# A fused two-block network on one core: reordering the steps where two stages meet, with two PSUM banks for the up products

## The chip, the cores and the metric

The kernel runs on one core of a Trainium2 chip. The metric is the device time of one execution in microseconds. A core has five instruction streams that run in order, each on its own, and meet through semaphores: TensorE (PE in the profile, with its weight loads as PEld), VectorE (DVE), ScalarE (ACT), GpSimd (POOL) and SyncE (SP, which here only starts transfers).

## The reference

Four batches of 1024 tokens with 128 channels pass through two blocks. Each block normalises, scales and shifts, applies a mixer, adds it back with a gate, and does the same again with a feed-forward part.

```python
# block 0, mixer: a state-space convolution; feed-forward: two layers of this
def _layer(x, ...):
    q, k, v = split(shift_token(x) @ wqkv)
    q, k = l2norm(q) * qs, l2norm(k) * ksc
    q, k = rotary_xpos(q, k)
    x = x + local_attention(q, k, v) @ wo
    a, g = split(layernorm(shift_token(x)) @ w1 + b1)
    return x + (a * gelu(g)) @ w2 + b2

# block 1, mixer: attention without a token-by-token product
sK = softmax(K^T); tran_V = einsum('bldh,blhe->blde', sK, V)
out = einsum('blhd,blde->blhe', softmax(Q), tran_V)

# block 1, feed-forward: a product, a butterfly, gelu, a butterfly, a product
h = gelu(butterfly(x @ W_exp + b_exp) + up_bias)
y = butterfly(h) @ W_con + b_con + down_bias
```

The two butterflies are linear, so the kernel multiplies them into the weights `wu` and `wd` once, on POOL, and the last stage is then two products with a gelu between.

## The kernel before

After the state-space mixer come six stages in a row: attention 0, FFN 0, attention 1, FFN 1, the linear stage (block 1's mixer) and the butterfly stage (block 1's feed-forward). An attention stage works through 32 tiles of 128 tokens, the other four through 8 groups of 512 tokens.

**Pipelines.** Every stage is, on each engine, a `Pipeline`: a list of pairs of a lag and a function. Step n calls, in the order of the list, each function for the tile or group n minus its lag, where that exists. So one engine works on several groups at a time, and the order of the list is the engine's order. The middle steps run as a hardware loop; the first `first` steps and the last ones are written out.

**Seams.** `in_turn` strings the stages together. Where stage a ends and stage b begins, a string of `MEET` says in which order a's draining steps (`a`) and b's leading steps (`b`, counted from step -1) are written out, the same on all four engines. What is left of b's leading steps follows behind.

**Attention.** For tile t, PE forms queries and keys (`qk`, L711 and L712) in banks 0 and 1, ACT squares them (L804), DVE sums (L848, L850), ACT takes a logarithm and an exponential for the inverse norm (`rnorm`, L809 and L812), DVE refines that (L856 to L860), adds an older tile's result (`residual`, L880), applies the norm (`normed`, L866) and thereby frees the banks for `qk` of tile t+1, and multiplies by cosines (L875); POOL adds the sines (L896, L903). PE turns the result (L725) and forms scores (L741); the softmax follows on DVE (L886) and ACT (L823), and PE and ACT turn the weights (L749, L817) and the output (L770, L829). ACT's list is `turned_q`, `turned_k`, `squares`, `turned_o`, `turned_p`, `rnorm`, `values`, `exponentials`. A function of ACT needs its table: the kernel names a table set by hand at L367 and, at tile 0 of each attention stage, at L801 (`natural_log_exp_and_others`, which holds Ln and Exp). Every other table load is put in when the program is built, directly ahead of an ACTIVATE whose function the set in hand does not have.

**FFN.** Three pairs of up products (L973, L974), three gelus on ACT (L1013), three products on DVE (`hidden`, L1043), a down product (L983), a residual (L1049) and, in FFN 1, the gate of the block (`coupled`, L1055).

**Linear stage.** PE turns group m (`pe_turn`, L922, one step ahead), DVE takes statistics (`dve_stats`, L935 to L944), POOL the inverse deviation (L948), ACT centres (L1244), PE turns back (L929), ACT scales (L1238), PE forms q, k and v (`qkv`, L1212 and L1213). DVE takes maxima and subtracts them (`maxima`, L1267, L1273, which signals `c_sub`), ACT copies the values (L1250, `c_v`) and takes exponentials (L1252), DVE sums (L1278), and DVE and POOL form products (L1184, L1302, L1335); PE sums those of POOL (`summed`, L1226) and DVE adds the result (L1309).

**Butterfly stage.** The same statistics; DVE centres (L954), PE turns back, ACT scales (`scaled`, L1397), PE forms four up products (`up`, L1362) into banks 2 to 5, ACT takes four gelus (`gelus`, L1390), PE forms the down product in bank 6 (L1370), DVE applies the gate (`gated`, L1413, L1416), PE turns the output in bank 7 (L1379), ACT copies it (L1402) and SP stores it.

Of the kernel before, what the change touches and what calls it, by code (L numbers as in the profile page):

```python
# [13 lines left out]
P = 128  # L14
# [99 lines left out]
def build(nc, a, out):  # L114
    with ExitStack() as ctx:
# [530 lines left out]
        class Pipeline:  # L646

            def __init__(self, eng, steps, stages, first, rounds, unroll):
                self.eng, self.steps, self.stages = eng, steps, stages
                self.first, self.rounds, self.unroll = first, rounds, unroll  # L650
                self.after = first + unroll * rounds

            def step(self, n, parity=None):
                for lag, f in self.stages:
                    if parity is not None:
                        f(n - lag, (parity - lag) % self.unroll)
                    elif 0 <= n - lag < self.steps:
                        f(n - lag, (n - lag) % self.unroll)
# [8 lines left out]

        MEET = ("abababab", "ababab", "abababab", "ababab", "abbabab")

        def in_turn(parts):  # L670

            for n in range(-1, parts[0].first):
                parts[0].step(n)
            for a, b, order in zip(parts, parts[1:], MEET):
                a.loop()
                drain, lead = a.after, -1
                for which in order:
                    if which == "a":
# [515 lines left out]
        def pe_linear(pe):  # L1194
# [34 lines left out]

            return Pipeline(pe, GROUPS, ((0, down_weights), (0, lambda m, p: pe_turn_back(pe, Q0, m, p)), (0, qkv), (1, summed(0)), (1, summed(1)), (-1, lambda m, p: pe_turn(pe, Q0, m, p, taken)), (1, summed(2)), (1, summed(3))), 3, 2, 2)  # L1230

        def act_linear(act):
# [25 lines left out]

            return Pipeline(act, GROUPS, ((0, down_weights), (1, exponentials), (0, centered), (0, scaled)), 3, 2, 2)

        def dve_linear(dve):
# [48 lines left out]

            return Pipeline(dve, GROUPS, ((1, maxima), (0, lambda m, p: dve_stats(dve, Q0, m, p)), (1, sums), (2, residual), (1, products)), 3, 2, 2)

        def pool_linear(pool):
# [25 lines left out]

            return Pipeline(pool, GROUPS, ((0, shifts), (1, products)), 3, 2, 2)  # L1340

# [7 lines left out]
        def pe_butterfly(pe):  # L1349
# [3 lines left out]
            def up(m, par):  # L1353
                if once(m, 0):
                    pe.wait_ge(s.wd, 2)
                    pe.wait_ge(s.c_sub, GROUPS * 2)
                    pe.wait_ge(s.c_v, GROUPS)
                    pe.wait_ge(s.c_kv, GROUPS * BY_POOL)
                within(pe, s.g_h, Q1, m + 1)
                for j in range(4):  # L1360
                    within(pe, s.d_g, 0, m * 4 + (j - 3))
                    pe.matmul(PS[:, 2 + j, :], wu[:, j * P:(j + 1) * P], HFG[:, par, :], start=True, stop=True).then_inc(s.d_up, 1)  # L1362

            def down(m, par):
                within(pe, s.d_g, 0, m * 4 + 4)
                within(pe, s.d_y, 0, m)
                if once(m, 0):
                    pe.wait_ge(s.c_x3, GROUPS)
                for j in range(4):
                    x = pe.matmul(PS[:, 6, :], wd[:, j, :], GD[:, par, j, :], start=(j == 0), stop=(j == 3))  # L1370
                x.then_inc(s.d_dn, 1)

            def turn_out(m, par):
                if once(m, 0):
                    pe.wait_ge(s.c_t, GROUPS * 2)
                within(pe, s.d_x4, 0, m + 1)
                within(pe, s.d_o, 0, m)
                for i in range(4):
                    x = pe.transpose(PS[:, 7, i * P:(i + 1) * P], XF[:, par, i * P:(i + 1) * P], ident[:, :])  # L1379
                x.then_inc(s.d_ot, 1)  # L1380

            return Pipeline(pe, GROUPS, ((3, turn_out), (1, up), (2, down), (0, lambda m, p: pe_turn_back(pe, Q1, m, p)),
                                              (-1, lambda m, p: pe_turn(pe, Q1, m, p, taken))), 4, 1, 2)

        def act_butterfly(act):
            def gelus(m, par):
                for j in range(4):
                    within(act, s.d_up, 0, m * 4 + j + 1)
                    within(act, s.d_dn, 0, m - 1)
                    act.activation(GD[:, par, j, :], PS[:, 2 + j, :], ACT.Gelu, bias=bcol[:, j:j + 1]).then_inc(s.d_g, 1)  # L1390

# [7 lines left out]
            def outputs(m, par):  # L1399
                within(act, s.d_ot, 0, m + 1)  # L1400
                within(act, stored[par], 0, (m >> 1) * 16)
                act.activation(OB[:, par, :, :], PS[:, 7, :].rearrange("p (i d) -> p i d", i=4), ACT.Copy).then_inc(s.d_o, 1)  # L1402

            return Pipeline(act, GROUPS, ((3, outputs), (1, gelus), (0, scaled)), 5, 1, 2)

        def dve_butterfly(dve):
            def gated(m, par):
# [4 lines left out]
                within(dve, s.d_x4, 0, m)  # L1412
                dve.tensor_scalar(YD, PS[:, 6, :], bcol[:, 4:5], gcol[:, 1, 1, cols(batch(m, 1), 1)], ALU.add, ALU.mult).then_inc(s.d_y, 1)  # L1413
                within(dve, s.d_y, 0, m + 1)
# [125 lines left out]
```

## Time and profile before

| what | value |
|---|---|
| median of three runs | 1110.36 us (1107.91 to 1110.46) |
| profiled execution, its own time | 1109.63 us |
| its span, first to last instruction | 1107.8 us |
| PE busy | 928.5 us (84%) |
| DVE busy | 750.0 us (68%) |
| POOL busy | 616.2 us (56%) |
| ACT busy | 584.7 us (53%) |
| mean granted TensorE clock | 0.936 of full speed |

The profiled execution lies 1.8 us outside its span and 0.7 us under the median. Times in rows count from the start of the span. The attention stages fill about 102 to 418 us and 475 to 794 us, FFN 0 ends near 490 us, FFN 1 near 882 us, the linear stage runs to about 1028 us and the butterfly stage to the end. A busy share is an average over stages with different limits, so each seam has to be read by itself in the timeline.

### The profile page before, as it was taken

The page shows a single profiled execution, that of the slowest core. Times are in us where ns is not written, and L with a number is a line of the kernel's source. Part 1 is how long each engine was busy: PE and PEld are TensorE (multiplying, and loading weights), DVE is VectorE, ACT ScalarE, POOL GpSimd, SP SyncE. Part 2 cuts the span into 40 slices and gives each one's busy share as a digit, 9 for nine tenths or more (in the row PEclk, how much of TensorE's full clock was granted, in tenths as well). Part 3 has the DMA queues.
Part 4 walks back from the last instruction along what each step waited for, and adds up shares of the span by engine and source line. Part 5 has one row for each costly group of instructions (what it writes and reads, how often), then busy time and mean ns, then how long its engine had stood idle before and what let it go on. Part 6 is the DMA issues. An engine that isn't in the chain of part 4 may idle for free.

```text
span 1107.8 us, 22718 instructions
## 1 busy us (share of the span) xinstructions
PE 928.5 (84%) x7813; PEld 632.2 (57%) x7813; DVE 750.0 (68%) x1593; ACT 584.7 (53%) x1337; POOL 616.2 (56%) x363
## 2 busy tenths in 40 slices
PE   2885799999999879979999999997888565763887
PEld 2673377777777654435777777775543254552443
DVE  3685677777777645556777777775466399996442
ACT  2826477777777642236777777775322222121443
POOL 1110676667766645867666666664657078875210
PEclk9995799999999999989999999999899878886999
DMA  8001111111111102212112111211111000000011
GB/s 241 1 1 28 59 42 39 37 44 39 36 36 44 24 19 99 80 31 69 37 38 47 37 36 36 48 34 30 39 57 67 10 9 20 9 1 0 10 29 38
DMA packets 40469, 44.41 MB, mean 40 GB/s; under 512 B 12179, under 2 KB 27486, under 8 KB 40030
## 3 DMA queue, kind: packets, MB, share of 16 engines
q1 hardware_dynamic: 38140, 43.46, 14.4%
q8 instruction: 29, 0.48, 0.2%
q10 hardware_dynamic: 2274, 0.26, 0.2%
q14 instruction: 26, 0.21, 0.1%
HBM read 18.27 MB, written 2.10 MB: 18 GB/s over the span
## 4 chain that ended last, share of the span: by engine, by line
PE 64%; DVE 17%; issue 7%; POOL 5%; ACT 4%; DMA 1%; DVEq 1%; ACTq 1%; POOLq 0%; SPq 0%
PE PS L711 6%; PE PS L716 6%; PE PS L741 6%; PE PS L762 6%; PE PS L776 5%; PE PS L712 5%; PE PS L749 5%; PE PS L725 5%; PE PS L770 3%; PE PS L973 3%; PE PS L1362 3%; PE PS L1370 2%; PE PS L974 2%; POOL arena L1335 2%; DVE PS L1302 2%
## 5 line engine op out<-in xcount | busy, mean ns | idle before, releaser
L896 POOL TENSOR_TENSOR arena<-arena,ropes 128x1024 f32<-128x1024 f32 x64 | 214.2, 3347 | 202.7 <-DVE arena L866 196.1
L903 POOL TENSOR_TENSOR arena<-arena 128x1024 f32<-128x1024 f32 x64 | 151.2, 2362 | 7.3 <-issue 2.4
L823 ACT ACTIVATE arena<-PS,mxs 128x128 f32<-128x128 f32 x512 | 138.6, 391 | 0.3 <-DVE mxs L886 0.3
L848 DVE TENSOR_REDUCE floor<-arena 128x16 f32<-128x1024 f32 x64 | 78.1, 1220 | 87.7 <-ACT arena L804 87.7
L948 POOL TENSOR_TENSOR rsg<-mvg,mhalf 128x4 f32<-128x4 f32 x32 | 32.4, 1012 | 144.9 <-DVE mvg L944 144.1
L804 ACT ACTIVATE arena<-PS 128x1024 f32<-128x1024 f32 x64 | 65.7, 1026 | 82.9 <-PE PS L712 82.9
L1013 ACT ACTIVATE arena<-PS,b1c 128x512 f32<-128x512 f32 (+1 forms) x48 | 32.9, 686 | 110.7 <-PE PS L974 110.7
L886 DVE TENSOR_REDUCE mxs<-PS 128x8 f32<-128x1024 f32 x64 | 78.3, 1224 | 17.8 <-PE PS L741 14.0
L875 DVE TENSOR_TENSOR arena<-arena,ropes 128x1024 f32<-128x1024 f32 x64 | 82.6, 1290 | 11.4 <-DVE arena L866 10.7
L711 PE MATMUL PS<-wqkv,arena 128*128 128x512 f32 x128 | 74.8, 667 | 17.0 <-DVE arena L866 13.2
L776 PEld LDWEIGHTS PS<-arena,wo 128*128 128x128 f32 x512 | 68.6, 196 | 32.7 <-issue 29.0
L1335 POOL TENSOR_TENSOR arena<-arena 128x1024 f32<-128x1024 f32 x32 | 67.5, 2141 | 23.9 <-DVE arena L1291 13.9
L749 PEld LDWEIGHTS PS<-ident,arena 128*128 128x128 f32 x512 | 61.1, 143 | 34.1 <-issue 34.1
L866 DVE TENSOR_TENSOR arena<-PS,nrm 128x1024 f32<-128x1024 f32 x64 | 78.3, 1223 | 0.3
L762 PE MATMUL PS<-arena 128*64 128x65 f32 x2048 | 73.8, 224 | 1.9 <-DVE XB L880 1.9
L725 PE MATMUL PS<-ident,arena 128*128 128x128 f32 x512 | 67.6, 276 | 7.1 <-POOL arena L903 7.1
L762 PEld LDWEIGHTS PS<-arena 128*64 128x64 f32 x2048 | 65.8, 137 | 12.6 <-issue 12.6
L716 PE MATMUL PS<-wqkv,arena 128*128 128x512 f32 x128 | 72.8, 651 | 0.0
L741 PE MATMUL PS<-arena 64*64 64x128 f32 x2048 | 72.7, 281 | 0.0
L776 PE MATMUL PS<-arena,wo 128*128 128x128 f32 x512 | 69.6, 280 | 2.7 <-ACT arena L829 2.7
L749 PE MATMUL PS<-ident,arena 128*128 128x128 f32 x512 | 67.9, 277 | 2.9 <-ACT arena L791 2.9
L712 PE MATMUL PS<-wqkv,arena 128*128 128x512 f32 x128 | 69.1, 623 | 0.0
(210 smaller groups left out, 1928.2 us busy)
## 6 DMA issues: line engine op xcount, KB each, us to landing
arena<-arena SPq DMA_DIRECT2D x128, 130.0 KB, 2.3
arena<-in_L_ffn_up_weights SPq DMA_DIRECT2D x9, 512.0 KB, 3.8
arena<-in_L_ffn_down_weights SPq DMA_DIRECT2D x9, 512.0 KB, 3.8
arena<-XA SPq DMA_DIRECT2D x128, 32.0 KB, 1.9
arena<-in_L_attn_x SPq DMA_DIRECT2D x2, 1024.0 KB, 6.6
arena<-XB SPq DMA_DIRECT2D x8, 256.0 KB, 2.2
out_x<-arena SPq DMA_DIRECT2D x8, 256.0 KB, 2.3
wqkv<-in_L_ffn_wqkv SPq DMA_DIRECT2D x2, 768.0 KB, 4.6
```

Source lines behind the costliest of these rows:

```text
L711: pe.matmul(PS[:, 0, :], HC[:, par, :], wqkv[:, 0:INNER], start=True, stop=True)
L712: pe.matmul(PS[:, 1, :], HC[:, par, :], wqkv[:, INNER:2 * INNER], start=True, stop=True).then_inc(s.qk, 1)
L716: pe.matmul(PS[:, 6, :], HC[:, par, :], wqkv[:, 2 * INNER:3 * INNER], start=True, stop=True).then_inc(s.v, 1)
L725: x = pe.transpose(PS[:, 2 + j, hp * P:(hp + 1) * P], QR[:, j, 2 * hp:2 * hp + 2, :], ident[:, :])
L741: x = pe.matmul(PS[o:o + WIN, 4 + w, hp * P:(hp + 1) * P], QH[rows, par % 2, hp, w * WIN:w * WIN + WIN], k, start=False, stop=(hp == PAIRS ...
L749: x = pe.transpose(PS[:, 2 + k // PAIRS, (k % PAIRS) * P:(k % PAIRS + 1) * P], EX[:, par % 2, k, :], ident[:, :])
L762: x = pe.matmul(PS[WIN * w:WIN * w + WIN, 6 + h // 4, (h % 4) * (DH + 1):(h % 4 + 1) * (DH + 1)], PTs[:, w * PAIRS + h // 2, (h % 2 ^ w) * ...
L776: x = pe.matmul(PS[:, 7, 0:P], wo[:, hp, :], OT[:, par % 2, hp, :], start=(hp == 0), stop=(hp == PAIRS - 1))
L823: x = act.activation(EX[:, par % 2, k, :], PS[:, 4 + k // PAIRS, (k % PAIRS) * P:(k % PAIRS + 1) * P], ACT.Exp, bias=mxs[:, k:k + 1])
L896: pool.tensor_tensor(QS, QN[:, par % 2], tab, ALU.mult).then_inc(s.qk_s, 1)
L903: pool.tensor_tensor(QR.rearrange(halves, x=2), QC.rearrange(halves, x=2), QS.rearrange(halves, x=2)[:, :, ::-1, :], ALU.add).then_inc(s.q ...
L1335: pool.tensor_tensor(QT[:, i, :, :].rearrange("p d (h e) -> p d h e", e=HD1), QKE[:, par, i, 0:D].rearrange("p (h d) -> p d h", d=HD1).uns ...
```

## The change

Three things are edited. The strings of `MEET` become words, and a leading step of b can be named by a part (`early`, `mid`, `late`), in which case only those functions of the step are called that carry the name; the count of leading steps moves on after a whole step or after `late`. Attention 0 into FFN 0 and attention 1 into FFN 1 keep their order. FFN 0 into attention 1 goes from `a b a b a b` to `a b b a a b`. FFN 1 into linear goes from `a b a b a b` to `a b:early a b:mid a b:late b`. Linear into butterfly goes from `a b b a b a b` to `a b b b a b a b`, and on PE to `a b b b b a a b`. In the butterfly stage the up products go to two banks in turn (4 and 5), the down product to bank 2, the output to bank 3, and the waits that guard those banks move with them.

```diff
-            def step(self, n, parity=None):
-                for lag, f in self.stages:
+            def step(self, n, parity=None, part=None):
+                for lag, f, *named in self.stages:
+                    if part is not None and part not in named:
+                        continue
                     if parity is not None:
                         f(n - lag, (parity - lag) % self.unroll)
                     elif 0 <= n - lag < self.steps:
...
-        MEET = ("abababab", "ababab", "abababab", "ababab", "abbabab")
+        MEET = ("a b a b a b a b", "a b b a a b", "a b a b a b a b", "a b b:early a b:mid a b:late b", "a b b b a b a b")
...
                 drain, lead = a.after, -1
-                for which in order:
+                for which in (b.meets or order).split():
                     if which == "a":
                         a.step(drain)
                         drain += 1
                     elif lead < b.first:
-                        b.step(lead)
-                        lead += 1
+                        part = which[2:] or None
+                        b.step(lead, part=part)
+                        lead += part is None or part == "late"
...
-            return Pipeline(pe, GROUPS, ((0, down_weights), (0, lambda m, p: pe_turn_back(pe, Q0, m, p)), (0, qkv), (1, summed(0)), (1, summed(1)), (-1, lambda m, p: pe_turn(pe, Q0, m, p, taken)), (1, summed(2)), (1, summed(3))), 3, 2, 2)
+            return Pipeline(pe, GROUPS, ((0, down_weights, "mid"), (0, lambda m, p: pe_turn_back(pe, Q0, m, p), "mid"), (0, qkv, "late"), (1, summed(0), "late"), (1, summed(1), "late"),
+                                         (-1, lambda m, p: pe_turn(pe, Q0, m, p, taken), "late"), (1, summed(2), "late"), (1, summed(3), "late")), 3, 2, 2)
...
-            return Pipeline(act, GROUPS, ((0, down_weights), (1, exponentials), (0, centered), (0, scaled)), 3, 2, 2)
+            return Pipeline(act, GROUPS, ((0, down_weights, "early"), (1, exponentials, "early"), (0, centered, "early"), (0, scaled, "mid")), 3, 2, 2)
...
                 if once(m, 0):
                     pe.wait_ge(s.wd, 2)
                     pe.wait_ge(s.c_sub, GROUPS * 2)
-                    pe.wait_ge(s.c_v, GROUPS)
-                    pe.wait_ge(s.c_kv, GROUPS * BY_POOL)
                 within(pe, s.g_h, Q1, m + 1)
                 for j in range(4):
-                    within(pe, s.d_g, 0, m * 4 + (j - 3))
-                    pe.matmul(PS[:, 2 + j, :], wu[:, j * P:(j + 1) * P], HFG[:, par, :], start=True, stop=True).then_inc(s.d_up, 1)
+                    within(pe, s.d_g, 0, m * 4 + (j - 1))
+                    pe.matmul(PS[:, 4 + j % 2, :], wu[:, j * P:(j + 1) * P], HFG[:, par, :], start=True, stop=True).then_inc(s.d_up, 1)
...
             return Pipeline(pe, GROUPS, ((3, turn_out), (1, up), (2, down), (0, lambda m, p: pe_turn_back(pe, Q1, m, p)),
-                                              (-1, lambda m, p: pe_turn(pe, Q1, m, p, taken))), 4, 1, 2)
+                                              (-1, lambda m, p: pe_turn(pe, Q1, m, p, taken))), 4, 1, 2, meets="a b b b b a a b")
```

The functions of the linear stage on DVE and POOL are all named `early`.

## Rows read from the trace of the kernel before

**Rows 1.** Engine busy time in a stretch of attention 1 (columns: engine busy, instructions)

```profile
600.00:734.00 134.00, 134.00 (x1562) 97.56 (x1562) 103.49 (x174) 101.72 (x250) 91.30 (x32) 1.00 0.16 38
```

**Rows 2.** Timeline of one tile in attention 1 (start, length, engine, line, idle before)

```profile
642.26 1.12 PE L711 MATMUL PS<-wqkv,arena 128*128 128x512 f32 x2
...
644.28 1.02 ACT L804 ACTIVATE arena<-PS 128x1024 f32<-128x1024 f32 x1 [1.01 <-PE PS L712]
...
646.09 1.02 ACT L817 ACTIVATE arena<-PS 128x1024 f32<-128x1024 f32 x1
646.99 0.22 ACT L809 ACTIVATE nrm<-nrm 128x16 f32<-128x16 f32 x1
...
649.25 0.29 DVE L880 TENSOR_TENSOR XB<-PS,XA 128x128 f32 x1 [0.52 <-PE PS L776]
...
650.79 1.12 PE L711 MATMUL PS<-wqkv,arena 128*128 128x512 f32 x2
```

**Rows 3.** Timeline where FFN 0 meets attention 1

```profile
474.94 0.68 ACT L1013 ACTIVATE arena<-PS,b1c 85x512 f32<-85x512 f32 x1 [1.15 <-PE PS L974]
...
479.35 0.75 DVE L1049 SCALAR_TENSOR_TENSOR XA<-PS,lgc,XB 128x512 f32<-128x512 f32 x1 [2.94 <-PE PS L983]
...
483.50 1.28 ACT L801 ACT_TABLE_LOAD   x1
...
484.31 2.84 PE L983 MATMUL PS<-arena,w 128*128 128x512 f32 x6
484.79 1.02 ACT L804 ACTIVATE arena<-PS 128x1024 f32<-128x1024 f32 x1
...
487.57 0.22 ACT L812 ACTIVATE nrm<-nrm 128x16 f32<-128x16 f32 x1
...
489.76 1.23 DVE L875 TENSOR_TENSOR arena<-arena,ropes 128x1024 f32<-128x1024 f32 x1
...
489.82 1.10 PE L711 MATMUL PS<-wqkv,arena 128*128 128x512 f32 x2 [2.66 <-DVE arena L866]
```

**Rows 4.** Timeline where FFN 1 meets the linear stage

```profile
865.57 0.75 DVE L1043 SCALAR_TENSOR_TENSOR arena<-PS,b1c,arena 85x512 f32<-85x512 f32 x1 [1.77 <-ACT arena L1013]
...
878.41 2.74 PE L983 MATMUL PS<-arena,w 128*128 128x512 f32 x6
...
882.64 1.28 DVE L1267 TENSOR_REDUCE arena<-PS 128x64 f32<-128x512 f32 x2
```

**Rows 5.** Timeline where the linear stage meets the butterfly stage

```profile
1002.36 0.89 DVE L935 BATCH_NORM_STATS2 stg<-PS 128x6 f32<-128x128 f32 x4 [6.40 <-PE PS L922]
...
1006.42 1.28 DVE L1267 TENSOR_REDUCE arena<-PS 128x64 f32<-128x512 f32 x2
...
1007.45 1.06 PE L922 MATMUL PS<-ident,arena 128*128 128x128 f32 x4
...
1009.06 1.06 ACT L1252 ACTIVATE arena<-arena 128x1024 f32<-128x1024 f32 x1 [0.33 <-DVE arena L1273]
1010.13 1.28 ACT L1390 ACT_TABLE_LOAD   x1
...
1018.03 8.42 POOL L1335 TENSOR_TENSOR arena<-arena 128x1024 f32<-128x1024 f32 x4 [4.42 <-issue]
...
1020.31 1.94 PE L1226 MATMUL PS<-ident,arena 128*128 128x128 f32 x8 [11.80 <-POOL arena L1335]
```

**Rows 6.** Timeline of the butterfly stage's first groups

```profile
1026.60 1.07 PE L1226 MATMUL PS<-ident,arena 128*128 128x128 f32 x8 [1.02 <-POOL arena L1335]
...
1027.50 3.60 PE L1362 MATMUL PS<-arena,wu 128*128 128x512 f32 x8
...
1028.56 0.69 ACT L1390 ACTIVATE arena<-PS,bcol 128x512 f32<-128x512 f32 x1 [17.15 <-PE PS L1362]
...
1032.54 3.70 PE L1362 MATMUL PS<-arena,wu 128*128 128x512 f32 x8 [0.57 <-ACT arena L1397]
...
1041.96 3.60 PE L1362 MATMUL PS<-arena,wu 128*128 128x512 f32 x8
```

More of the change, by code:

```diff
@@ L646, in build, with __init__ @@
         class Pipeline:
-            def __init__(self, eng, steps, stages, first, rounds, unroll):
+            def __init__(self, eng, steps, stages, first, rounds, unroll, meets=None):
+                self.meets = meets
                 self.eng, self.steps, self.stages = eng, steps, stages
@@ L1309, in residual @@
                 dve.scalar_tensor_tensor(X1[:, cols(m * BANK, BANK)], PS[:, 6, :], gcol[:, 1, 0, b], XB[:, cols(gtok(m), BANK)], ALU.mult, ALU.add).then_inc(s.c_x3, 1)
-            return Pipeline(dve, GROUPS, ((1, maxima), (0, lambda m, p: dve_stats(dve, Q0, m, p)), (1, sums), (2, residual), (1, products)), 3, 2, 2)
+            return Pipeline(dve, GROUPS, ((1, maxima, "early"), (0, lambda m, p: dve_stats(dve, Q0, m, p), "early"), (1, sums, "early"), (2, residual, "early"), (1, products, "early")), 3, 2, 2)
         def pool_linear(pool):
@@ L1338, in products @@
                                        ALU.mult).then_inc(s.c_qt, 1)
-            return Pipeline(pool, GROUPS, ((0, shifts), (1, products)), 3, 2, 2)
+            return Pipeline(pool, GROUPS, ((0, shifts, "early"), (1, products, "early")), 3, 2, 2)
         cut5, cut6 = Cut(cut4.at), Cut(cut.at)
@@ L1367, in down @@
                 if once(m, 0):
-                    pe.wait_ge(s.c_x3, GROUPS)
+                    pe.wait_ge(s.c_v, GROUPS - 1)
+                    pe.wait_ge(s.c_kv, (GROUPS - 1) * BY_POOL)
                 for j in range(4):
-                    x = pe.matmul(PS[:, 6, :], wd[:, j, :], GD[:, par, j, :], start=(j == 0), stop=(j == 3))
+                    x = pe.matmul(PS[:, 2, :], wd[:, j, :], GD[:, par, j, :], start=(j == 0), stop=(j == 3))
                 x.then_inc(s.d_dn, 1)
@@ L1374, in turn_out @@
                 if once(m, 0):
-                    pe.wait_ge(s.c_t, GROUPS * 2)
+                    pe.wait_ge(s.c_v, GROUPS)
+                    pe.wait_ge(s.c_kv, GROUPS * BY_POOL)
                 within(pe, s.d_x4, 0, m + 1)
@@ L1378, in turn_out @@
                 for i in range(4):
-                    x = pe.transpose(PS[:, 7, i * P:(i + 1) * P], XF[:, par, i * P:(i + 1) * P], ident[:, :])
+                    x = pe.transpose(PS[:, 3, i * P:(i + 1) * P], XF[:, par, i * P:(i + 1) * P], ident[:, :])
                 x.then_inc(s.d_ot, 1)
             return Pipeline(pe, GROUPS, ((3, turn_out), (1, up), (2, down), (0, lambda m, p: pe_turn_back(pe, Q1, m, p)),
-                                              (-1, lambda m, p: pe_turn(pe, Q1, m, p, taken))), 4, 1, 2)
+                                              (-1, lambda m, p: pe_turn(pe, Q1, m, p, taken))), 4, 1, 2, meets="a b b b b a a b")
         def act_butterfly(act):
@@ L1389, in gelus @@
                     within(act, s.d_dn, 0, m - 1)
-                    act.activation(GD[:, par, j, :], PS[:, 2 + j, :], ACT.Gelu, bias=bcol[:, j:j + 1]).then_inc(s.d_g, 1)
+                    act.activation(GD[:, par, j, :], PS[:, 4 + j % 2, :], ACT.Gelu, bias=bcol[:, j:j + 1]).then_inc(s.d_g, 1)
             def scaled(m, par):
@@ L1401, in outputs @@
                 within(act, stored[par], 0, (m >> 1) * 16)
-                act.activation(OB[:, par, :, :], PS[:, 7, :].rearrange("p (i d) -> p i d", i=4), ACT.Copy).then_inc(s.d_o, 1)
+                act.activation(OB[:, par, :, :], PS[:, 3, :].rearrange("p (i d) -> p i d", i=4), ACT.Copy).then_inc(s.d_o, 1)
             return Pipeline(act, GROUPS, ((3, outputs), (1, gelus), (0, scaled)), 5, 1, 2)
@@ L1412, in gated @@
                 within(dve, s.d_x4, 0, m)
-                dve.tensor_scalar(YD, PS[:, 6, :], bcol[:, 4:5], gcol[:, 1, 1, cols(batch(m, 1), 1)], ALU.add, ALU.mult).then_inc(s.d_y, 1)
+                dve.tensor_scalar(YD, PS[:, 2, :], bcol[:, 4:5], gcol[:, 1, 1, cols(batch(m, 1), 1)], ALU.add, ALU.mult).then_inc(s.d_y, 1)
                 within(dve, s.d_y, 0, m + 1)
```

## The prediction

> **What bounds the kernel now.** I read the engine shares of the page first, then the busy time of each engine in a stretch of attention 1, then the timeline of one tile, and then the three seams that change. In attention 1 PE is busy for 134.00 of 134.00 us, ACT for 101.72 [rows 1]. From one tile's `qk` to the next, 642.26 to 650.79, pass 8.53 us [rows 2]. So PE bounds the stage, and ACT has 8.53 x (134.00 - 101.72) / 134.00 = 2.05 us free in each tile. The seams are bounded otherwise: one chain runs through all engines and PE waits. Ahead of the last sums of the linear stage PE stands idle for 11.80 us [rows 5]; this is the hole that the early butterfly groups could fill.
>
> **FFN 0 into attention 1: the order.** Step 0 of attention 1 now stands ahead of FFN 0's step 8. On ACT this puts `squares(0)` and `rnorm(0)` ahead of the three gelus of group 7. The hand-written load of the joint Ln and Exp set stands in `squares` of tile 0 only. Gelu then evicts that set, and nobody names it again. Square is needed next, then Ln, then Exp, for tile 1 and every later one. A load put in by the builder serves the function that it stands ahead of; the builder goes function by function, and the first sets of its list for Ln and for Exp are different ones. So from tile 1 on I expect two loads in every tile, ahead of L809 and ahead of L812, 62 in 31 tiles. No row of before shows an automatic load for Ln, so both ends stay open: none after the first, or two in each tile.
>
> **What a load costs.** It took 1.28 us, with the next ACTIVATE 0.01 us behind it (483.50 to 484.79) [rows 3], and another began as the exponential ended (1009.06 + 1.06, 1010.13) [rows 5]; I take 1.30 us. The Trainium skill (ScalarE: Activation LUTs, What ACT_TABLE_LOAD costs) adds a drain of about 1.38 us to each switch. Neither side of these loads shows it, so the trace disagrees.
>
> **A tile with two loads.** Two loads, 2.60 us, exceed ACT's free 2.05, so the least a tile can lose is 0.55 us; the most is the whole 2.60. I take the chain that closes on itself through `qk`. From `qk` to Square 2.02 (642.26 to 644.28). From Square to the end of `turned_p` 2.83 (646.09 + 1.02) [rows 2]; up to there Ln's load can't start, since ACT runs in order. Then load 1.30, Ln 0.22 [rows 2], load 1.30, Exp 0.22. From the end of Exp to the next `qk`, over the refinement and `normed`, 2.03 (487.79 to 489.82) [rows 3], and about 0.20 for the older tile's residual (0.29) [rows 2] that stands between. The sum is 10.12 us, 1.59 more than 8.53. DVE's maxima, which hold up the refinement now, fall under the loads. PE is then idle for 1.6 us a tile; work that it does in the shadow stays there. In tiles 1 to 3 Ln's load falls into a wait for DVE, as there is no `turned_p` yet or only one; I take 1.0 each. 28 x 1.59 + 3.0 = 47.5 us.
>
> **The seam itself.** The joint load can start when the gelu at 474.94 has ended, 475.62, and Square(0) at 476.93, where it was at 484.79: 7.86 earlier. Tile 0's cosines then end at 490.99 - 7.86 = 483.13 and only then does DVE take FFN 0's residual that stood at 479.35. From there to the last down product passed 4.96 (479.35 to 484.31), so it starts near 488.1, and `qk(1)` follows 2.6 behind, at 490.7 instead of 489.82 [rows 3]: +0.9, between 0 and +2. Gelu's own load hides under DVE's work on tile 0. POOL's queue keeps its order: attention has nothing on POOL before step 1. SP's queue is not touched; the transfers of the next FFN's weights wait for FFN 0's last residual, which is due behind the down product as now.
>
> **FFN 1 into the linear stage.** The words say that statistics go inside the FFN's end; the code does not do that. At the three named places the count still stands at -1, where only functions with lag -1 exist, and that is PE's `pe_turn`, which is `late`. `early` and `mid` are empty. So everything of step 0 comes after the whole FFN, and `pe_turn(0)` moves behind the last down product. That product can start when `hidden` ends, 865.57 + 0.75 = 866.3, instead of 878.41. DVE was free for the maxima 4.23 us behind its start (882.64) [rows 4]; now it takes the statistics there, at 870.6, 4.3 later than now, when they follow `hidden` at 866.3. `qkv(0)` ended at about 878.1, just ahead of `pe_turn(1)` and the down product; 4.3 later is 882.4, and the maxima, which waited for DVE until 882.64, start at 882.5 to 882.8. The down product filled a wait before, and the statistics wait for it now: the two cancel. I take 0, from -1 to +1. SP's third transfer into `HSG` waits for `pe_turn(0)` and so moves too, some 13 us, but its reader stands more than 15 us behind.
>
> **Linear into butterfly.** DVE now does statistics and centring of group 1 ahead of the linear stage's maxima(7). They need `pe_turn(1)`, done at 1007.45 + 1.06 = 1008.5, and take, with POOL's step, 4.06 us (1002.36 to 1006.42); the maxima start at 1012.6 instead of 1006.42. The differences are ready 2.6 us after that, 1015.3. `up(0)` waits for them (banks 4 and 5), and on PE the rest of steps 1 and 2 is queued behind. On ACT four gelus and `scaled(1)` now stand ahead of exponentials(7). From `up(0)` to the end of `scaled(1)` passed 5.04 us (1027.50 to 1032.54) [rows 6]. PE comes out of 6.8 idle us, and after 11.80 idle us eight transposes took 1.94 instead of 1.07 [rows 5, 6], the lower clock level, which adds up to 3.4; I take 7. Then a copy, a load back to Exp (1.30) and the exponential (1.06), 2.6 together: it ends at 1024.9 instead of 1010.12. DVE's sums and POOL's products wait for just that. POOL's last product ended 16.33 us behind the exponential (1018.03 + 8.42), so now at 1041.2.
>
> On PE `summed(7)` stands behind step 2, whose `pe_turn_back(2)` needs centring of group 2; that needs POOL's inverse deviation, queued behind POOL's products. So the later part of the 4.06 (2.4), two turns (1.06 at the lower level, half at the higher, so 1.5), 32 transposes in `summed(7)` (4.3 at 1.07 for eight, 7.8 at 1.94 [rows 5, 6]; I take 5.5) and an output turn (0.5) follow: `up(2)` at 1051.1 instead of 1041.96 [rows 6]. `up(0)`, `up(1)` and `down(0)`, three times 3.6 less their overlaps or 10.3 us of PE work, are then already done and the hole is filled, but the chain that made the hole has grown by 14.8 us. Net +9.1, between +5.5 and +13. The third load, back to gelu, is in ACT's idle time.
>
> **Two banks.** The third up product now waits for the first gelu, which ends 1.06 + 0.69 = 1.75 us after `up` starts (1027.50, 1028.56) [rows 6]; two of the four products take half of 3.60, less a little overlap, so the bank comes free at about the moment when it is wanted, and a hand-off is left, 0.1 to 0.3 in each of six later groups: +1.2, between 0 and 2.5. The other moved banks cost nothing: their waits (`c_v`, `c_kv`) are for work done long before.
>
> **Sum.** 47.5 + 0.9 + 0 + 9.1 + 1.2 = 58.7 us on the profiled execution's 1109.63 (span 1107.8 and 1.8 around it; 0.7 under the median): 1168.3 us.
>
> **Rivals.** *One joint load* (0.08): the load ahead of tile 1's Ln brings the joint set and no more follow. It falls into ACT's wait for DVE, PE bounds the stage as now, and 0.9 + 9.1 + 1.2 = 11.2 remain: 1121 us. The Trainium skill (ScalarE activation tables: per-element evaluation and per-set limits, Table sets in the compiler and the runtime) describes such a placement, by the longest run. For it speaks that such a set exists (L801 names it); against it, that a load goes by the one function behind it.
>
> *Each switch also drains* (0.02): 1.38 us more on 62 loads that already exceed the slack, 86 us: 1254 us. Against it: 0.01 us on either side of the loads [rows 3, 5]. This is what the skill's page on the load would give.
>
> *Faster, the hole is filled for free* (0.03): the joint set as above, and `up(0)`, `up(1)` and `down(0)`, 10.3 us, run in PE's idle 11.80 us [rows 5] without delaying exponentials(7): 1109.6 - 10.3 + 0.9 + 1.2 = 1101 us. It decides by whether exponentials(7) ends before about 1012; for that DVE would have to deliver the differences before centring group 1, which its order forbids.
>
> That `early` and `mid` are empty is part of the forecast; if they acted, the FFN 1 seam might gain its 4.3 us of later statistics, and the time, 1164, stays inside the range.
>
> **How the numbers follow.** The forecast has 0.87. Its low end is 28 x 1.3 + 2.5 - 1 + 5.5 + 0 = 43 (1153), its high end 28 x 1.9 + 4 + 2 + 1 + 13 + 2.5 = 76 (1185). The bounds of the tile, 0.55 and 2.60, reach further, so I widen to 1148 and 1190. 0.3%, 3.3 us, is about what a measurement of this kernel can tell from no change. Faster 0.03, same 0.02 (a mix of the last rival with a seam that costs), slower 0.95.
>
> **What would show it.** Right: 62 more loads at L809 and L812, 28 tiles about 10.1 us apart, ACT and not PE full in attention 1; attention 0 unchanged; maxima of the linear stage within 1 us of its FFN's end as now; the last linear exponential 15 us later relative to the statistics of butterfly group 0. Wrong: one load in the stage and tiles still 8.5 us apart, or loads hidden in ACT's waits with tiles near 9.1.

## The result and the profile after

The changed kernel takes 1167.63 us (median of four executions, 1167.46 to 1170.09), the kernel before 1109.80 beside it. The ratio over all executions is 1.0529 (1.0521 for the medians), its 95% interval 1.051 to 1.0549. The forecast was 1168.3. The total fits, but two of its terms were wrong by more than ten microseconds, in opposite directions. The profiled execution took 1170.09 us, the longest of the four, with a span of 1168.3 against 1107.8; so the landmarks below add up to 60.5 us, where the medians differ by 57.8. One later execution, 1856.83 us in the run that names the table set again, stands far outside the rest and is left out of that run's ratio.

From the page, PE's busy time (share of the span, instructions) and ACT's busy tenths in 40 slices:

```profile
PE 934.7 (80%) x7813; PEld 632.8 (54%) x7813; DVE 752.7 (64%) x1593; ACT 667.3 (57%) x1402; POOL 616.9 (53%) x363
...
ACT  2735677777777432479888888887422232213142
```

PE does what it did (928.5 us before). ACT is at 8 tenths through the slices of attention 1, where the kernel before has 7; over the span it is busy 667.3 us instead of 584.7. The groups of ACT's table loads (count, busy time, mean in ns, idle time ahead):

```profile
L813 ACT ACT_TABLE_LOAD x31 | 39.8, 1283 | 0.6
L816 ACT ACT_TABLE_LOAD x31 | 39.8, 1283 | 2.7
```

Before, there were 7 loads in all. Now L813 (Ln) and L816 (Exp) have 31 each, 79.6 us together; three more stand at the two seams. The busy times in a stretch of attention 1 of the same length, with the columns, of [rows 1]:

```profile
660.00:794.00 134.00, 110.47 (x1278) 79.81 (x1280) 84.37 (x141) 115.44 (x232) 72.28 (x26) 0.99 0.14 32
```

PE is no longer full, and ACT has risen from 101.72 to 115.44 us. Here is where the 60.5 us of the span arose. Lines of the changed kernel stand 3 to 5 further down than before (L711 is now L715). The starts are read from the timelines of both kernels; the last column is the difference of the one before it.

| Landmark | before | after | later by | added there |
|---|---|---|---|---|
| qk(1) of attention 1 | 489.82 | 490.97 | 1.15 | +1.2 |
| qk(4) | 514.74 | 518.30 | 3.56 | +2.4 |
| qk(31) | 744.37 | 800.26 | 55.89 | +52.3 |
| first up product of FFN 1 | 782.18 | 842.26 | 60.08 | +4.2 |
| end of the last `hidden` of FFN 1 | 866.32 | 928.13 | 61.81 | +1.7 |
| maxima(0) of the linear stage | 882.64 | 933.68 | 51.04 | -10.8 |
| butterfly statistics(0) | 1002.36 | 1053.39 | 51.03 | 0.0 |
| up(2) of the butterfly | 1041.96 | 1101.32 | 59.36 | +8.3 |
| end | 1107.8 | 1168.3 | 60.5 | +1.1 |

The timeline of the seam where FFN 0 meets attention 1 (start, length, engine, line, idle before), which answers to [rows 3]:

```profile
480.12 1.28 ACT L1017 ACT_TABLE_LOAD   x1
...
490.97 1.02 PE L715 MATMUL PS<-wqkv,arena 128*128 128x512 f32 x2
...
493.93 1.28 ACT L813 ACT_TABLE_LOAD   x1
...
495.65 1.28 ACT L816 ACT_TABLE_LOAD   x1
```

The joint set had been loaded for tile 0 ahead of these rows, at 475.81; gelu's set evicts it at 480.12, and tile 1 already loads for Ln (493.93) and for Exp (495.65). One later tile, which answers to [rows 2]:

```profile
779.55 1.13 PE L715 MATMUL PS<-wqkv,arena 128*128 128x512 f32 x2
...
781.57 1.02 ACT L808 ACTIVATE arena<-PS 128x1024 f32<-128x1024 f32 x1 [0.84 <-PE PS L716]
...
783.45 1.02 ACT L821 ACTIVATE arena<-PS 128x1024 f32<-128x1024 f32 x1
...
784.49 1.28 ACT L813 ACT_TABLE_LOAD   x1
...
785.78 0.22 ACT L813 ACTIVATE nrm<-nrm 128x16 f32<-128x16 f32 x1
...
786.11 1.28 ACT L816 ACT_TABLE_LOAD   x1
...
787.40 0.22 ACT L816 ACTIVATE nrm<-nrm 128x16 f32<-128x16 f32 x1
...
788.43 0.29 DVE L884 TENSOR_TENSOR XB<-PS,XA 128x128 f32 x1 [0.19 <-issue]
...
788.64 1.22 DVE L870 TENSOR_TENSOR arena<-PS,nrm 128x1024 f32<-128x1024 f32 x1
...
788.87 1.15 PE L766 MATMUL PS<-arena 128*64 128x65 f32 x32 [1.85 <-DVE XB L884]
...
789.95 1.12 PE L715 MATMUL PS<-wqkv,arena 128*128 128x512 f32 x2
```

From `qk` to `qk` pass 10.40 us instead of 8.53. ACT is the chain from Square (781.57) to Exp (787.40 + 0.22); then DVE refines, adds the older tile's residual (L884) and normalises (L870), and only behind that come `pv` (L766) and the next `qk`.

The seam into the linear stage, which answers to [rows 4]:

```profile
916.77 0.60 PE L926 MATMUL PS<-ident,arena 128*128 128x128 f32 x4
...
918.35 0.88 DVE L939 BATCH_NORM_STATS2 stg<-PS 128x6 f32<-128x128 f32 x4
...
926.46 0.60 PE L933 MATMUL PS<-ident,arena 128*128 128x128 f32 x4
...
928.18 2.85 PE L987 MATMUL PS<-arena,w 128*128 128x512 f32 x6 [1.12 <-DVE arena L1047]
...
933.68 1.29 DVE L1272 TENSOR_REDUCE arena<-PS 128x64 f32<-128x512 f32 x2 [1.08 <-PE PS L1217]
```

`pe_turn(0)` (L926) runs at 916.77, 11.4 us ahead of FFN 1's last down product; statistics, centring and `pe_turn_back` (926.46) are done when that starts (928.18), `qkv(0)` follows on its heels, and the maxima stand at 933.68. The seam into the butterfly, which answers to [rows 5, 6]:

```profile
1053.39 0.89 DVE L939 BATCH_NORM_STATS2 stg<-PS 128x6 f32<-128x128 f32 x4 [6.39 <-PE PS L926]
...
1063.64 1.28 DVE L1272 TENSOR_REDUCE arena<-PS 128x64 f32<-128x512 f32 x2
...
1066.35 5.89 PE L1365 MATMUL PS<-arena,wu 128*128 128x512 f32 x8 [6.79 <-DVE arena L1278]
...
1073.82 1.28 ACT L1257 ACT_TABLE_LOAD   x1
...
1075.11 1.06 ACT L1257 ACTIVATE arena<-arena 128x1024 f32<-128x1024 f32 x1
...
1084.08 8.40 POOL L1340 TENSOR_TENSOR arena<-arena 128x1024 f32<-128x1024 f32 x4 [4.41 <-issue]
...
1094.90 1.12 PE L933 MATMUL PS<-ident,arena 128*128 128x128 f32 x4 [11.27 <-DVE arena L958]
...
1096.67 4.38 PE L1230 MATMUL PS<-ident,arena 128*128 128x128 f32 x32
...
1101.32 2.93 PE L1365 MATMUL PS<-arena,wu 128*128 128x512 f32 x6
```

The maxima(7) stand 10.25 us behind the statistics (4.06 before), exponentials(7) 21.72 (6.70 before), behind four gelus, `scaled(1)` and a load; `summed(7)` waits on PE until `pe_turn_back(2)` (1094.90).

### The profile page after: what moved, and what is told of

Read it like the earlier page. It is cut to its first block, busy times and chain, and to the rows that moved or that the text cites. A ratio compares the mean times of both kernels' runs of the same rounds, so it can differ in the third digit from the quotient of the medians.

```text
span 1168.3 us, 22782 instructions
## 1 busy us (share of the span) xinstructions
PE 934.7 (80%) x7813; PEld 632.8 (54%) x7813; DVE 752.7 (64%) x1593; ACT 667.3 (57%) x1402; POOL 616.9 (53%) x363
## 3 DMA queue, kind: packets, MB, share of 16 engines
q1 hardware_dynamic: 38140, 43.46, 13.9%
## 4 chain that ended last, share of the span: by engine, by line
PE 50%; DVE 19%; issue 12%; ACT 11%; POOL 4%; DMA 1%; ACTq 1%; DVEq 1%; POOLq 0%; SPq 0%
PE PS L715 6%; PE PS L766 6%; PE PS L716 5%; PE PS L753 5%; ACT L813 3%; PE PS L745 3%; PE PS L720 3%; PE PS L780 3%; PE PS L774 3%; ACT arena L821 2%; PE PS L1365 2%; PE PS L977 2%; PE PS L729 2%; PE PS L1374 2%; DVE PS L1307 2%
## 5 line engine op out<-in xcount | busy, mean ns | idle before, releaser
L766 PE MATMUL PS<-arena 128*64 128x65 f32 x2048 | 74.6, 225 | 52.0 <-DVE XB L884 51.2
L808 ACT ACTIVATE arena<-PS 128x1024 f32<-128x1024 f32 x64 | 65.7, 1026 | 82.4 <-PE PS L716 82.4
L766 PEld LDWEIGHTS PS<-arena 128*64 128x64 f32 x2048 | 66.9, 138 | 64.0 <-issue 64.0
L715 PE MATMUL PS<-wqkv,arena 128*128 128x512 f32 x128 | 76.1, 678 | 20.1 <-DVE arena L870 16.2
L879 DVE TENSOR_TENSOR arena<-arena,ropes 128x1024 f32<-128x1024 f32 x64 | 82.6, 1290 | 11.4 <-DVE arena L870 10.7
L870 DVE TENSOR_TENSOR arena<-PS,nrm 128x1024 f32<-128x1024 f32 x64 | 78.3, 1223 | 0.3
```

The lines of the kernel that those rows point to most:

```text
L715: pe.matmul(PS[:, 0, :], HC[:, par, :], wqkv[:, 0:INNER], start=True, stop=True)
L766: x = pe.matmul(PS[WIN * w:WIN * w + WIN, 6 + h // 4, (h % 4) * (DH + 1):(h % 4 + 1) * (DH + 1)], PTs[:, w * PAIRS + h // 2, (h % 2 ^ w) * ...
L879: dve.tensor_tensor(QC, QN[:, par % 2], tab, ALU.mult).then_inc(s.qk_c, 1)
```

## The experiments

Each time is a median; each ratio is to the kernel before on the same chip and carries a 95% interval.

**Undo the seam between FFN 0 and attention 1.**

```diff
-        MEET = (..., "a b b a a b", "a b a b a b a b", ...)
+        MEET = (..., "a b a b a b", "a b a b a b a b", ...)
```

> The changed kernel with the old order between FFN 0 and attention 1; everything else of the change stays. Theory (gelu evicts the joint Ln and Exp set, and every later tile of attention 1 loads two tables): the 62 loads are gone, PE is full again in attention 1 with tiles 8.5 us apart, and the time loses the 61.8 us by which the end of FFN 1 was late. What is left are the seam into the linear stage (-10.8), the seam into the butterfly (+8.3) and the banks (+1.1): 1109.8 - 1.4 = 1108.4 us. Rival, the loads follow from something else than this order: still two in each tile, 1167 us. Rival, the landmarks mislead and the order took only the 48.4 us that were forecast: 1119 us.

Measured: 1111.76 us, 0.9996 [0.9981, 1.0012]. All 62 loads are gone and tiles are 8.5 us apart. So this one string is the whole loss, and the rest of the change nets to about nothing; the -1.4 us that its terms in the table add up to (-10.8 + 8.3 + 1.1, a ratio of 0.9987) lies within the interval.

**Keep the new order, name the set again.**

```diff
-                if once(t, 0):
+                if once(t, 0) or L and once(t, 1):
                     act.preload_act_table_set("natural_log_exp_and_others")
```

> The changed kernel with its new order, and the joint Ln and Exp set named a second time, ahead of tile 1's Square in attention 1. Theory (the loads are the whole loss, and the order of the work at this seam costs about 1): at most three loads at the seam and none in the 30 later tiles, tiles 8.5 us apart, 1108.4 + 0.9 + up to 1.3 for the added load = 1109 to 1111 us. Rival, the early tile 0 itself delays the stage (DVE does its norms and cosines ahead of FFN 0's residual, and what is late there stays late): no loads, but 1115 us or more.

Measured: 1109.97 us, 0.9984 [0.9963, 1.0005]. Its loads of the joint set:

```profile
L805 ACT ACT_TABLE_LOAD x3 | 3.8, 1283 | 0.1
```

and its busy times in the stretch of [rows 1]:

```profile
600.00:734.00 134.00, 134.00 (x1573) 97.42 (x1569) 103.44 (x172) 101.72 (x249) 91.16 (x32) 1.00 0.17 39
```

PE is full again. One added load replaces 62: the loads are the loss, not the early tile 0. From the first `qk` of attention 0 to qk(4) of attention 1 pass 411.32 us (104.14 to 515.46), and 411.10 in the kernel before (103.64 to 514.74). The runs that keep the old order have 410.6 to 412.4, so no cost of the order itself shows.

**Move the residual ahead of the refinement, in both attention stages.**

```diff
-            return tiles(dve, (..., (0, refined), (4, residual), (0, normed), ...))
+            return tiles(dve, (..., (4, residual), (0, refined), (0, normed), ...))
```

> The changed kernel with DVE's residual of the older tile moved ahead of the refinement in the attention stages. In a tile with two loads the residual stands between the refinement and normed, so both the next qk (over normed) and pv (over bank 7) wait for it, though the projection that it reads ended 2 us before. Theory: it now runs in DVE's wait for the Exp, normed starts 0.2 to 0.4 earlier, the 28 tiles lose that from their 10.4 us: 1167.6 - 28 x 0.3 = 1159 us (1156 to 1163). Rival, the chain is held by the loads on ACT and the refinement alone and the residual lies in a hand-off: 1167 us. Attention 0, where PE is full, should not change.

Measured: 1170.80 us, 1.0529 [1.0500, 1.0558]: as if nothing had happened, and yet neither theory is right. In attention 1 the stretch from qk(1) to qk(31) shrank from 309.29 to 296.19 us, 13.1 less. In attention 0, where tiles load no table, FFN 0's first up product came at 422.86 instead of 406.19, 16.7 later. A tile there:

```profile
306.28 0.21 ACT L816 ACTIVATE nrm<-nrm 128x16 f32<-128x16 f32 x1
...
306.76 1.05 PE L780 MATMUL PS<-arena,wo 128*128 128x128 f32 x8
...
308.19 0.29 DVE L884 TENSOR_TENSOR XB<-PS,XA 128x128 f32 x1 [1.03 <-PE PS L780]
...
308.40 0.17 DVE L860 TENSOR_TENSOR nrm<-nrm 128x16 f32<-128x16 f32 x1
...
310.39 1.10 PE L715 MATMUL PS<-wqkv,arena 128*128 128x512 f32 x2 [0.61 <-DVE arena L870]
```

The Exp is done at 306.49, but the residual waits for the projection on PE (306.76) and holds the refinement back to 308.40; PE then idles 0.61 us ahead of `qk`, and the period goes from 8.52 to 9.14. I had expected no change where PE is full: that fell.

**The same in attention 1 alone.**

```diff
-            return tiles(dve, (..., (0, refined), (4, residual), (0, normed), ...))
+            middle = ((4, residual), (0, refined)) if L else ((0, refined), (4, residual))
+            return tiles(dve, (..., *middle, (0, normed), ...))
```

> The changed kernel with the residual ahead of the refinement in attention 1 alone. In the run where both stages had it, attention 1 was 13.1 us shorter between qk(1) and qk(31), and attention 0 gave it back. Theory: the 13.1 stay, 1167.6 - 13.1 = 1154.5 us, 1.040 of the kernel before, tiles 9.97 us apart instead of 10.4. Rival, the shorter tiles came only with what attention 0 left behind: 1167 us.

Measured: 1153.78 us, 1.0382 [1.0348, 1.0415], 13.9 us under the changed kernel's median; from qk(1) to qk(31) pass 296.16 us instead of 309.29. A tile of it:

```profile
756.08 1.12 PE L715 MATMUL PS<-wqkv,arena 128*128 128x512 f32 x2 [0.20 <-DVE arena L870]
...
763.06 0.29 DVE L884 TENSOR_TENSOR XB<-PS,XA 128x128 f32 x1 [0.95 <-PE PS L780]
...
764.81 1.22 DVE L870 TENSOR_TENSOR arena<-PS,nrm 128x1024 f32<-128x1024 f32 x1
...
766.09 1.12 PE L715 MATMUL PS<-wqkv,arena 128*128 128x512 f32 x2 [0.20 <-DVE arena L870]
```

The residual now lies under the second load, the period is 9.9 to 10.0. So in a tile bounded by ACT and DVE its 0.29 us and the hand-offs around it were on the path. They account for 9.2 of the 13.1 us, 0.4 in each of the 23 tiles from tile 8 on. Another 3.6 are three long tiles of the changed kernel (10.7, 12.0 and 12.1 us), which neither run with the residual moved has; tiles 4 to 7 gave the last 0.3.

**Only the seam between FFN 1 and the linear stage.** The kernel before, with the parts and

```diff
-        MEET = (..., "a b a b a b", "a b b a b a b")
+        MEET = (..., "a b b:early a b:mid a b:late b", "a b b a b a b")
```

> The kernel before with one part of the change: the order of FFN 1 into the linear stage, with the parts early, mid and late. Theory (step 0 of the linear stage is taken up between the last steps of FFN 1, a whole step -1 stands ahead of early): hidden of group 7 to the maxima of group 0 goes from 16.32 us to 5.6, and nothing behind gives it back: 1109.8 - 10.8 = 1099.0 us. Rival (the price that the forecast set, as if early and mid were empty): 0, between 1108.8 and 1110.8. Rival, the gain is eaten behind the seam by the transfers or by POOL: between the two.

Measured: 1100.41 us, 0.9897 [0.9872, 0.9921]. From FFN 1's last up product to maxima(0) pass 9.01 us instead of 19.78, and nothing behind gives the 10.8 back. A second time, on the chip of the last run below:

> The kernel before with the order into the linear stage alone, a second time, beside the run with four banks on one chip: 0.990 of the kernel before, some 2 us above the other one.

It gave 1100.54 us, 0.9908 [0.9881, 0.9936].

**The order that the forecast priced.** The leading whole `b` is left out:

```diff
-        MEET = (..., "a b b:early a b:mid a b:late b", "a b b a b a b")
+        MEET = (..., "a b:early a b:mid a b:late b", "a b b a b a b")
```

> The kernel before with the order into the linear stage that the forecast priced by mistake: a, early, mid, a, late, with no whole step of b ahead, so that early and mid find no function with work and pe_turn(0) stands behind the last down product. The forecast gave this 0, from -1 to +1, because the down product had filled a wait and the statistics wait for it instead: 1.000 of the kernel before. Rival: the statistics are 4.3 us later and nothing gives that back, 1.004.

Measured: 1110.17 us, 0.9983 [0.9966, 0.9999]. Two rows of its timeline:

```profile
870.27 0.88 DVE L939 BATCH_NORM_STATS2 stg<-PS 128x6 f32<-128x128 f32 x4
...
882.89 1.29 DVE L1272 TENSOR_REDUCE arena<-PS 128x64 f32<-128x512 f32 x2 [10.96 <-PE PS L1217]
```

The statistics start behind the last down product, at 870.27 (forecast 870.6), and the maxima are 20.46 us behind the last up product, 0.7 more than before. The price of 0 was right for this order, within the noise; it is not the order of the change.

**Only the seam into the butterfly, and only its banks.** The kernel before, with the last element of `MEET`, PE's own order and the new banks; then with the banks alone, in the old order (`MEET` and PE's order as before). Of the banks:

```diff
-                    within(pe, s.d_g, 0, m * 4 + (j - 3))
-                    pe.matmul(PS[:, 2 + j, :], wu[:, j * P:(j + 1) * P], HFG[:, par, :], start=True, stop=True).then_inc(s.d_up, 1)
+                    within(pe, s.d_g, 0, m * 4 + (j - 1))
+                    pe.matmul(PS[:, 4 + j % 2, :], wu[:, j * P:(j + 1) * P], HFG[:, par, :], start=True, stop=True).then_inc(s.d_up, 1)
```

> The kernel before with the last part of the change alone: the order of the linear stage into the butterfly, with its banks. Theory (exponentials of group 7 are pushed back by centring of group 1 on DVE and by four gelus, a scaling and two loads on ACT, and the early up products buy back only part): +8.3 at the seam and +1.1 behind it, 1109.8 + 9.4 = 1119.2 us, 1.0085 of the kernel before. Rival, the hole of PE is filled for free and the +8.3 came from what stood ahead of the seam: 1099 to 1110 us.

> The kernel before with two banks for the up products, and the other banks that move with them, in the old order. Theory: the third up product of a group waits for the first gelu, 0.19 us in each of 8 groups, +1.1 to +1.5: 1111 us, 1.0010 to 1.0014 of the kernel before. Rival, the two banks are what makes the butterfly slow (a wait of a whole gelu, 0.69, in each of two later products): +11 us. Rival, nothing: 1.0000.

Measured: 1119.61 us, 1.0087 [1.0063, 1.0111], and 1112.93 us, 1.0026 [1.0010, 1.0041]. The first is what the table of landmarks says. The second is higher than expected, but its interval reaches down to +1.1. Its profile is 1.6 us longer than before, 1.1 of it between up(2) and the end (66.97 us instead of 65.84). A row of one of its groups,

```profile
1054.74 0.69 ACT L1395 ACTIVATE arena<-PS,bcol 128x512 f32<-128x512 f32 x1 [0.36 <-PE PS L1365]
```

where the third gelu waits 0.36 us for its product; that wait was 0.17 in the kernel before.

**ACT alone goes back.** Like the first run of this section, and

```diff
-            return Pipeline(act, GROUPS, (...), 5, 1, 2)
+            return Pipeline(act, GROUPS, (...), 5, 1, 2, meets="a b b a b a b")
```

> Like the run with the old order at FFN 0, and besides ACT alone takes the old order into the butterfly: the exponentials of group 7 stand ahead of gelus(0) and scaled(1) again; PE, DVE and POOL keep the new one. Theory (ACT's order sets the price): the differences of group 7 are ready at about 1007.4 in the frame of that run, so the exponential ends at 1008.5 instead of 1017.7, POOL's products and all behind them come 9.2 us earlier, up(2) at about 1034 instead of 1043: 1111.8 - 9.2 = 1102.6 us, 0.991 of the kernel before. Rival (DVE's centring of group 1 ahead of the maxima is the price): that is still there, and of the 8.3 us no more than 3 return: 1109 us. Rival (PE's order, step 2 ahead of summed(7), is the price): up(2) stays where it is, 1111 us.

Measured: 1101.40 us, 0.9916 [0.9895, 0.9936]. Its timeline has maxima(7), exponentials(7) and up(2) here:

```profile
1003.87 1.27 DVE L1272 TENSOR_REDUCE arena<-PS 128x64 f32<-128x512 f32 x2
...
1006.50 1.06 ACT L1257 ACTIVATE arena<-arena 128x1024 f32<-128x1024 f32 x1 [6.51 <-DVE arena L1278]
...
1033.34 1.88 PE L1365 MATMUL PS<-arena,wu 128*128 128x512 f32 x4
```

The maxima stand as far behind the statistics (993.61) as in the changed kernel, 10.26 us, but the exponential follows them at once, and up(2) is 39.73 us behind the statistics: 39.60 in the kernel before, 47.93 in the changed one. So ACT's order was the price of this seam. The later maxima on DVE cost 6.2 us up to the end of the exponential (13.95 us behind the statistics instead of 7.76), and the up products done early pay for them: from the end of POOL's last product to up(2) pass 9.45 us instead of 15.51.

**Divide step 2 on PE.** On top of that, PE's `turn_out`, `up` and `down` are named early, its turns late:

```diff
-   meets="a b b b b a a b")
+   meets="a b b b b:early a b:late a b")
```

> Like the run before this one, and on PE step 2 of the butterfly is divided: up(1) and down(0) ahead of summed(7), the turns of groups 2 and 3 behind it. Theory (with ACT's order mended, PE holds summed(7) back until POOL's products, the inverse deviation and the centring of group 2 are done, though three of four products are ready before): summed(7) runs between POOL's products, 4.6 us leave the chain ahead of up(2), 1102.6 - 4 = 1098.5 us, 0.988 of the kernel before. Rival, summed(7) then stands at half the clock between waits and the chain through POOL and the centring of group 2 is as long: 1102 us.

Measured: 1097.57 us, 0.9887 [0.9863, 0.9912]. The end of `summed(7)` and up(2) in its timeline:

```profile
1024.57 1.06 PE L1230 MATMUL PS<-ident,arena 128*128 128x128 f32 x8 [0.22 <-POOL arena L1340]
...
1028.85 3.36 PE L1365 MATMUL PS<-arena,wu 128*128 128x512 f32 x7
```

`summed(7)` ends with POOL's last product instead of behind `pe_turn_back(2)`, and up(2) stands 34.73 us behind the statistics (994.12), 5.0 less than in the run before it. The intervals of the two runs overlap a little; the two profiles are what tells them apart.

**Four banks again from group 2 on.**

```diff
-                    pe.matmul(PS[:, 4 + j % 2, :], wu[...
+                    pe.matmul(PS[:, 4 + (j % 2 if two else j), :], wu[...
...
```

`two` holds for groups 0 and 1. The banks of the gelus and the waits ahead of the up products change with it; up(2) now also waits for the linear stage's last residual.

> Like the run with step 2 divided, and from group 2 on the up products have four banks again (4 to 7; 6 and 7 are free once residual and products of group 7 are done). Theory (with two banks the third product of each later group waits about 0.19 us for the first gelu): from up(2) to the end 65.8 us instead of 66.95, about 1 us less than that run, 1096.5 us, 0.988 of the kernel before. Rival: the new wait of up(2) for the last residual of the linear stage costs as much as the banks give back, up(2) is 1 us later and the time stays at 1097.6 us.

Measured: 1097.14 us, 0.9866 [0.9840, 0.9893]. From up(2) to the end pass 65.97 us (66.95 in the run before it, 65.84 in the kernel before), the expected microsecond. It has the lowest ratio: with the order at FFN 0 undone, the early statistics kept and the last seam mended. But its interval overlaps that of the run before it and that of the early statistics alone, so it is not shown to be faster than either.

## Why the forecast held in sum and missed in two steps

**Two loads in each tile: held.** Attention 0 is unchanged, its qk(31) at 368.53 against 368.39. Gelu evicts the joint set, and from tile 1 on Ln and Exp load one set each (62 loads of 1.283 us). The rival with one joint load fell. The Trainium skill (ScalarE: Activation LUTs, Table sets: the hidden batching unit) counts one load for a logarithm followed by an exponential, because one set holds both; the trace disagrees, 31 times two, unless that set is named. The rival in which each switch also drains fell too: 785.78 - 784.49 = 1.29 us from a load to the Ln behind it. What the Trainium skill (ScalarE: Activation LUTs, What ACT_TABLE_LOAD costs) adds, some 1.38 us, does not show on either side: 0.02 us ahead of the load, 0.01 behind it.

**The size of a tile: missed, +13.4.** Forecast for attention and its seam were 47.5 + 0.9; the end of FFN 1 is 61.8 late. The failed step is "28 x 1.59": the loss was not the same in every tile, and it did not end with the last one. It has three pieces.

The first is in the hand-offs. The sum of the chain was 10.12 us: 2.02 to Square, 2.83 to the end of `turned_p`, 3.04 over both loads, 2.23 to the next `qk`. The tile above has 2.02, 2.90, 3.13 (and 0.02 of hand-off ahead) and 2.33, about 0.1 more in each of three terms. The forecast had read the last term's 2.03 at tile 0, whose steps are written out, and used it for tiles of the hardware loop. In the changed kernel tiles 4 to 7, written out too, come 9.93 to 9.98 apart, less than forecast; from tile 8 on, in the loop, most come 10.31 to 10.41 apart. In the loop 0.11 us pass between Ln and the second load and 0.19 ahead of the residual; in the written-out tile at 528.28 the load follows Ln after 0.02 us and the residual follows the refinement at once.

The second is in two tiles that took 12.0 and 12.1 us (one more took 10.7). The busy times of two neighbouring stretches, with the granted clock behind the counts:

```profile
684.50:695.00 10.50, 8.64 (x104) 6.29 (x101) 6.63 (x11) 9.14 (x20) 5.66 (x2) 1.00 0.14 33
695.00:707.00 12.00, 10.16 (x101) 6.87 (x100) 6.63 (x11) 8.96 (x19) 5.71 (x2) 0.86 0.11 26
```

The long tile has a clock of 0.86: its two `qk` groups run for the most part at the lower level, 1.2 GHz (1.69 and 1.91 us instead of 1.12 and 1.02). In the tile ahead of it PE had idled 1.85 us before `pv`; ahead of the other long tile it was 2.13 us.

The third is behind qk(31), where +4.2 arise up to FFN 1. Of these, 1.8 are tile 31's own loads, which the 28 include (from its `qk` to its `pv` 9.24 us instead of 7.42). The other 2.4 lie in the last 10 us ahead of FFN 1, here in the changed kernel and in the kernel before:

```profile
832.00:842.00 10.00, 8.22 (x58) 7.55 (x60) 3.01 (x14) 3.57 (x4) 4.82 (x5) 0.50 0.16 52
772.00:782.00 10.00, 5.94 (x61) 5.50 (x60) 3.60 (x15) 3.79 (x5) 6.45 (x6) 0.83 0.20 66
```

The clock is 0.50 instead of 0.83, and the last `pv` takes 1.94 us instead of 1.15. From qk(31) to FFN 1 pass 42.0 us; the kernel before has 37.8, and the runs without the loads 36.2 to 39.0.

The forecast had taken PE's idle time in the tiles as free. The two runs with the residual moved bear on that: they keep all 62 loads, but PE waits less. A stretch of attention 1 in the second of them:

```profile
600.00:700.00 100.00, 86.49 (x1006) 62.24 (x1008) 67.48 (x111) 90.86 (x181) 57.50 (x21) 1.00 0.14 33
```

PE is idle for about 1.35 us in each tile there, against 1.8 in the changed kernel. Neither run has a tile above 10.1 us from tile 4 on, and both have a clock of 0.83 ahead of FFN 1 and 39.4 and 39.6 us behind qk(31). So in these profiles the drops of the clock go with the longer waits of PE, and not with the loads as such. There is one profile of each run, and the changed kernel's is of its longest execution; no run changes PE's waits alone, so that they cause the drops is not shown.

The last 1.7 us lie inside FFN 1. There the runs without the loads spread from 80.3 to 82.4 us between the first and the last up product (80.68 before, 82.41 after), so the 1.7 are not shown to be the loads' doing. In all: +9.4 in the 27 tiles from tile 4 on against 1.59 each, +4.3 behind the last one (4.2 + 1.7 less the 1.59 of tile 31), -0.3 at the seam and in tiles 1 to 3.

**FFN 1 into the linear stage: missed, -10.8 instead of 0.** I read the string without its second `b`, and the section on the change drops it in its prose, too (the diff there has it). With that `b`, step -1 runs whole, the count stands at 0, and `early`, `mid` and `late` are the parts of step 0. So "`early` and `mid` are empty" and "the words say ...; the code does not do that" were wrong: the change does what its words say. The order that I had read does cost 0, as the run with it shows; it was a reading of the code that failed, not a price. The closing remark, 4.3 us if the parts acted, was too small as well, since centring, the turn back and `qkv(0)` move ahead with the statistics.

**Linear into butterfly: held, +8.3 for +9.1.** Exponentials(7) came 15.0 us later against the statistics, forecast 14.8; from `up(0)` to the end of `scaled(1)` passed 7.28 us, forecast 7; `summed(7)` took 4.38 for 5.5, at a higher clock than I took. What the working did not separate is which engine sets the price. The faster rival was refused because DVE delivers the differences behind centring of group 1, with 1012 as the point of decision. In the run with ACT's old order the differences are just as late, the exponential ends 13.95 us behind the statistics (about 1016 in the frame of before), and the seam still costs nothing. That point was too strict.

**Two banks: held,** +1.1 for +1.2, and four banks give it back.

So the sum was right by luck: +13.4 in attention and -10.8 at the linear stage nearly cancel. With the string read rightly and the measured -10.8 for it, the same working would have given 1157.5 us, 10 too low.

## What to carry to other kernels

A table set that is named by hand lasts only until the next function outside it: when you move work across such a point, follow ACT's order of functions to the end of the loop, and name the set again behind the last foreign one. When leading work of the next stage goes ahead of the last work of this one, decide it engine by engine: here the early products on PE paid for the delay on DVE, and the order on ACT was what the seam lost, 8.3 us. On PE a whole step was too coarse; dividing it gave 5.0 us more. An operation that is free beside one bottleneck is on the path beside another: the residual ahead of the refinement gave 13.1 us in one attention stage and cost 16.7 in the other. And read a hand-off in the form in which the code will run: written-out tiles here were 0.4 us shorter than those of the loop.

## What the runs showed of the hardware

In a stage that PE no longer fills, idle time of 1.8 us in each 10.4 us tile came with single drops to the lower clock level (two of 27 tiles, 1.7 us each) and with a granted clock of 0.50 instead of 0.83 in the stretch behind the stage. Idle time of 1.35 us in each 9.97 us tile came with neither. PE's busy time hardly tells it: 934.7 us against 928.5. A table load keeps ACT for 1.28 us each time, with 0.02 us between `turned_p` and Ln's load and 0.01 between its end and Ln. And a tile with the same functions took 0.4 us longer in the hardware loop than written out, most of it in hand-offs: 0.11 us instead of 0.02 ahead of the second load, and 0.19 instead of none ahead of the residual.
